# Two-layer graph network on one core: the one-hot window of a 512-edge batch is 64 nodes wide instead of 128

### What does this kernel compute?

```python
def _L0_gnn_ref(x, edge_index, edge_attr, eps, W1, b1, W2, b2):
    msg = jax.nn.relu(x[src] + edge_attr)
    aggr = jax.ops.segment_sum(msg, dst, num_segments=N)
    z = (1.0 + eps) * x + aggr
    h = jax.nn.relu(z @ W1 + b1)
    return h @ W2 + b2

def _L1_gnn_ref(h, edge_feat, dist, src, dst, W1, b1, W2, b2, W3, b3):
    bf = jnp.exp(-gamma * (dist[:, None] - muk) ** 2)
    bf = _ssp(bf @ W1 + b1)
    bf = _ssp(bf @ W2 + b2)
    cut = _smooth_cutoff(dist)[:, None]
    msg = h[src] * edge_feat * bf * cut
    node_h = jax.ops.segment_prod(msg, dst, num_segments=N)
    return _ssp(node_h @ W3 + b3)

h = jnp.maximum(_layernorm(x, axis=-1), 0.0)
x = x + _L0_gnn_ref(h, edge_index, edge_attr_128, ...)
h = jnp.maximum(_layernorm(x, axis=-1), 0.0)
x = x + _L1_gnn_ref(h, edge_attr_128, edge_weight, src, dst, ...)
```

### What does the change do?

The window has 64 nodes (`WIDE`) in place of 128. The one-hot of a batch has four tiles of 64 columns, the products with it and the window are 64 columns wide, and a batch is sent edge by edge when it reaches beyond 64 nodes.

```diff
+WIDE = 64
@@
-    AW = NN + P + 1
+    AW = NN + WIDE + 1
@@
-        hot = [sb(f"hot{i}", [P, B]) for i in range(2)]
+        hot = [sb(f"hot{i}", [P, T * WIDE]) for i in range(2)]
@@
-        node_row, cap_column = bank[7][:, 0:P], bank[7][:, P:P + 1]
+        node_row, cap_column = bank[7][:, 0:WIDE], bank[7][:, WIDE:WIDE + 1]
@@ def one_hot(engine, tile, places):
-            return engine.tensor_tensor(rows(tile), node_row.unsqueeze(1).to_broadcast([P, T, P]),
-                                        places.rearrange("p a t -> p (a t)").unsqueeze(2).to_broadcast([P, T, P]), ALU.is_equal)
+            return engine.tensor_tensor(tile[:].rearrange("p (t n) -> p t n", t=T), node_row.unsqueeze(1).to_broadcast([P, T, WIDE]),
+                                        places.rearrange("p a t -> p (a t)").unsqueeze(2).to_broadcast([P, T, WIDE]), ALU.is_equal)
@@ TensorE, first stage
-                        last = nc.tensor.matmul(bank[6][:, k * P:(k + 1) * P], mb[k][:, t * P:(t + 1) * P],
-                                                hot[k][:, t * P:(t + 1) * P], start=(t == 0), stop=(t == T - 1))
+                        last = nc.tensor.matmul(bank[6][:, k * WIDE:(k + 1) * WIDE], mb[k][:, t * P:(t + 1) * P],
+                                                hot[k][:, t * WIDE:(t + 1) * WIDE], start=(t == 0), stop=(t == T - 1))
@@ TensorE, second stage
-                    window = bank[6][:, 0:P]
+                    window = bank[6][:, 0:WIDE]
@@
-                    nc.tensor.matmul(window, ones_bf[0:1, :], ones_bf[0:1, :], start=True, stop=False)
+                    nc.tensor.matmul(window, ones_bf[0:1, :], ones_bf[0:1, 0:WIDE], start=True, stop=False)
@@
-                                                hot[k][:, t * P:(t + 1) * P], start=False, stop=(t == T - 1))
+                                                hot[k][:, t * WIDE:(t + 1) * WIDE], start=False, stop=(t == T - 1))
@@ VectorE, which batches go edge by edge
-            V.scalar_tensor_tensor(bad, flat_place, float(P - 1), bad, ALU.is_gt, ALU.add).then_inc(bad_ready, 1)
+            V.scalar_tensor_tensor(bad, flat_place, float(WIDE - 1), bad, ALU.is_gt, ALU.add).then_inc(bad_ready, 1)
@@ def into_acc
-                    window(acc[:, bass.ds(first, P)]).then_inc(done, 1)
+                    window(acc[:, bass.ds(first, WIDE)]).then_inc(done, 1)
@@ first stage
-                        return V.tensor_tensor(columns, columns, bank[6][:, k * P:(k + 1) * P], ALU.add)
+                        return V.tensor_tensor(columns, columns, bank[6][:, k * WIDE:(k + 1) * WIDE], ALU.add)
@@ second stage
-                        return V.tensor_tensor(columns, columns, bank[6][:, 0:P], ALU.mult)
+                        return V.tensor_tensor(columns, columns, bank[6][:, 0:WIDE], ALU.mult)
```

More of the change, by code:

```diff
@@ L704, in _ @@
             dve.wait_ge(bad_read, 1)
-            V.tensor_copy(node_row, iota[:])
+            V.tensor_copy(node_row, iota[:, 0:WIDE])
             V.memset(cap_column, EXP_CAP)
@@ L709, in code_of @@
             def code_of(b):
-                return dve.value_load(code[0:1, bass.ds(b, 1)], min_val=0, max_val=AW - P)
+                return dve.value_load(code[0:1, bass.ds(b, 1)], min_val=0, max_val=AW - WIDE)
             def into_acc(first, ready, window, one_edge, done):
@@ L860, in _ @@
             dve.wait_ge(b_norm, NG)
-            link(V.tensor_copy(node_row, iota[:]))
+            link(V.tensor_copy(node_row, iota[:, 0:WIDE]))
             dve.wait_ge(acc_ones, NG)
```

### What did one profiled run look like?

How to read it: one execution, slowest core, us unless ns; L and a number is a source line. 1 busy time by engine, 2 the same in 40 slices (tenths; PEclk the granted TensorE clock), 3 DMA queues, 4 the chain that set the end, 5 groups by cost and what they waited for, 6 DMA issues and landing times.

```text
span 4444.1 us, 83771 instructions
## 1 busy us (share of the span) xinstructions
PE 3316.7 (75%) x19078; PEld 2432.7 (55%) x19078; DVE 3465.9 (78%) x5782; ACT 3009.5 (68%) x6621; POOL 3234.3 (73%) x3400
## 2 busy tenths in 40 slices
PE   3877777777777777777767777777777777777775
PEld 2555555545555445555436666666666666666663
DVE  7998888989988888888886666666666666666665
ACT  5877777777777777777675555555555555555555
POOL 2777777777777777777547777777777777777775
PEclk9999999999999999999988888888888888888888
DMA  5777777777777777777753333333333333333334
GB/s 196 207 209 207 208 208 207 208 208 208 209 209 207 206 207 208 207 208 208 188 191 107 104 104 104 107 105 105 104 104 106 105 105 105 106 104 106 105 104 151
DMA packets 372825, 705.97 MB, mean 159 GB/s; under 512 B 83216, under 2 KB 83344, under 8 KB 372768
## 3 DMA queue, kind: packets, MB, share of 16 engines
q1 hardware_dynamic: 265104, 482.27, 35.1%
q0 software_dynamic: 107664, 223.19, 21.6%
HBM read 569.86 MB, written 135.27 MB: 159 GB/s over the span
## 4 chain that ended last, share of the span: by engine, by line
POOL 71%; issue 23%; DVE 2%; DMA 1%; ACT 1%; PE 1%; SPq 0%; DVEq 0%; POOLq 0%; ACTq 0%
POOL gathered L330 70%; DMA gathered<-in_x_rows 1%; DVE stats L648 0%; DMA edges<-x_cols 0%; ACT message L384 0%; DVE mean_var L663 0%; DVE logs L737 0%; DVE logs L793 0%; DMA gathered<-h,src_i 0%; DMA h<-message 0%; POOL gathered L360 0%; PE bank L504 0%; DVE newton L657 0%; PE bank L530 0%; ACT logs L407 0%
## 5 line engine op out<-in xcount | busy, mean ns | idle before, releaser
L330 POOL DMA_INDIRECT gathered<-h,src_i x3328 | 3179.4, 955 | 1102.9 <-issue 1013.7
L480 ACT ACTIVATE start_rows<-gathered,cut_start 128x128 f32<-128x128 f32 x1664 | 648.5, 390 | 876.0 <-DMA gathered<-h,src_i 863.9
L504 PE MATMUL bank<-ident,message 128*128 128x128 f32 x3428 | 602.7, 305 | 274.9 <-DVE acc L755 216.1
L853 DVE TENSOR_TENSOR bank<-bank,edges 128x512 f32<-128x512 f32 x416 | 291.0, 700 | 589.9 <-PE bank L504 585.6
L504 PE MATMUL bank<-ident,start_rows 128*128 128x128 f32 x1664 | 323.5, 320 | 562.4 <-ACT message L482 562.2
L407 ACT ACTIVATE logs<-logs 128x1024 f32<-128x1024 f32 (+1 forms) x418 | 440.5, 1054 | 380.9 <-DVE logs L737 380.9
L530 PE MATMUL bank<-basis,w 128*128 128x512 f32 x832 | 470.2, 647 | 242.2 <-ACT basis L436 239.1
L482 ACT ACTIVATE message<-gathered,cut_rest 128x128 f32<-128x128 f32 x1664 | 641.9, 386 | 0.0
L504 PEld LDWEIGHTS bank<-ident,message 128*128 128x128 f32 x3428 | 436.7, 156 | 372.2 <-ACT message L412 305.5
L504 PEld LDWEIGHTS bank<-ident,start_rows 128*128 128x128 f32 x1664 | 198.4, 154 | 655.9 <-ACT message L482 463.0
L605 PE MATMUL bank<-hot,scan_rows 128*128 128x128 f32 x3328 | 548.1, 316 | 0.0
(11 more groups left out here) (105 smaller groups left out, 5092.6 us busy)
## 6 DMA issues: line engine op xcount, KB each, us to landing
spread<-in_dist_rows SPq DMA_DIRECT2D x416, 256.0 KB, 4.1
edges<-in_edge SPq DMA_DIRECT2D x416, 256.0 KB, 3.2
filtered_edges<-filtered SPq DMA_DIRECT2D x416, 256.0 KB, 2.3
edges<-filtered_edges SPq DMA_DIRECT2D x416, 256.0 KB, 2.6
gathered<-h,src_i POOLq DMA_INDIRECT x3328
h<-message SPq DMA_DIRECT2D x50, 256.0 KB, 2.1
gathered<-in_x_rows SPq DMA_DIRECT2D x25, 256.0 KB, 2.7
edges<-in_x_cols SPq DMA_DIRECT2D x25, 256.0 KB, 3.6
```

Source lines behind the costliest of these rows:

```text
L330: pool.indirect_dma_start(out=ga[b % 4][:, t * P:(t + 1) * P], out_offset=None, in_=table, in_offset=bass.IndirectOffsetOnAxis(ap=src_i[:, ...
L480: nc.scalar.activation(start_rows[k][:, t * P:(t + 1) * P], ga[u][:, t * P:(t + 1) * P], ACT.Copy, scale=cut_start[:, bass.ds(s * T + t, 1)])
L504: last = nc.tensor.transpose(out_bank[:, t * P:(t + 1) * P], tile_of(t), ident[:])
L853: V.tensor_tensor(bank[k][:], bank[k][:], eb[r][:], ALU.mult).then_inc(start_done, 1)
```

### How long did it take before?

| | |
|---|---|
| time, median of 3 runs | 4442.9 us (4440.0 to 4446.77) |
| the profiled execution: its time, its span | 4445.91 us, 4444.1 us |
| TensorE busy, its weight loads | 3316.7 us (75%), 2432.7 us (55%) |
| VectorE busy | 3465.9 us (78%) |
| ScalarE busy | 3009.5 us (68%) |
| GpSimd busy | 3234.3 us (73%) |
| chain that ended last | POOL 71%; issue 23%; DVE 2%; DMA 1%; ACT 1%; PE 1% |
| of it by line | POOL gathered L330 70% |

### Faster or slower?

The edit hardly moved the run time (+0.24%).

The changed kernel takes 4452.66 us (median of 17 runs, 4446.84 to 4458.77), the kernel before 4441.23 us (17 runs, 4438.02 to 4446.77). The ratio is 1.0024 with a 95% interval of 1.0017 to 1.0032: slower by 11.4 us, where a gain of 1 to 3 us was forecast. The profiled execution of the changed kernel has a time of 4449.59 us and a span of 4447.8 us; that is 3.7 us over the profiled execution before, less than the medians differ.

The account below looks back on a forecast made before the run. GpSimd's gathers were taken to bound both stages, 416 batches at some 5 us twice, unchanged; only the drains would shorten, by 1 to 3 us in all. Forecast 4441 us, between 4428 and 4453.

Parts of the forecast that it names:

- a gain of 1 to 3 us: Drain after the last gather of each stage: a few batches' latency shortened by some 0.5 us each, 1 to 3 us in all.
- GpSimd bounds both stages: Both stages: GpSimd waited 0.6 us in the whole run for VectorE to release a buffer, never for TensorE.
- no batch went edge by edge: Both stages: 512 edges cover about 30 nodes, so no batch beyond 64 nodes and no edge loops were counted.
- VectorE saved what was estimated: One-hot 0.41 us and window 0.21 us, 0.34 us less a batch, or 140 us of VectorE's time in each stage.
- it idled longer before a batch landed: Both stages: VectorE and TensorE only idle longer before the next batch lands, so their saved work is off the path.
- the count, the size and the rate of the gathers stay: Both stages: gathers unchanged, 416 batches at some 5 us twice, so none of the saved work lies on the path.
- VectorE's load as a possible reason: First-stage gathers, 959 ns against 945 ns: if VectorE's load slows them, part of some 20 us returns; faster 0.13.
- TensorE's clock: First stage: less work may lower the clock; a tenth of 416 batches slipping 1 us gives about 4485 us; slower 0.10.

### Why was the prediction wrong?

The prediction forecast a gain of 1 to 3 us, next to nothing: GpSimd's gathers of source rows set the time, and nothing in the change touches them. What was right: GpSimd bounds both stages in every trace, within a stage it waited for another engine's result for less than 2 us in a run, no batch went edge by edge, VectorE saved what was estimated (417 and 211 ns for the one-hot and the window, 0.33 us less a batch), and it idled longer before a batch landed, as was said. That 4452.66 us still lies at the upper end of the stated range, 4428 to 4453 us, owes to a small loss and not to the reasoning.

The step that failed is the sentence that the count, the size and the rate of the gathers stay, so that none of the change lies on the path. The rate did not stay. A gather of the first stage that begins while VectorE's message add is running (the add of gathered rows and edges, 0.69 us, both inputs in SBUF) stands still until the add has ended, and ends 0.82 us after it. What the first stage's gathers were busy for beyond their ordinary duration, a surplus that no wait shows, was 23.0 us before the change and 30.0 us after it, and in a second pair of traces, on one chip, 39.4 and 45.4 us. In these four traces 143 and 176 gathers were held, and 212 and 232.

This is the main cause of the 11.4 us. With the add's second input taken from PSUM (which leaves the edges out of the message) the long gathers vanish: the kernel before goes from 4456.25 to 4424.22 us, and the changed kernel takes 4424.23 us with the same edit, so that nothing is left of the difference. The changed kernel was not run without the edit on that chip; without it, it took 11.4 and 8 us more than the kernel before in the two comparisons there are.

The prediction came close to the cause: it saw 959 ns a gather in the first stage against 945 ns in the second, and named VectorE's load as a possible reason, but expected that a VectorE with less work could only give time back. With the add's second input in PSUM the gathers took 946 ns on average in the same window of the first stage (500 to 2000 us), so the 959 ns were the hold-ups. What counts is when one particular instruction runs, not how busy the engine is. VectorE was busy for 0.85 of the first stage's window in place of 0.90, and the gathers lost more.

The add was not moved by a VectorE that came free earlier, as was first supposed. The add waited for its rows to land, before the change and after it:

```profile
L745 DVE TENSOR_TENSOR message<-gathered,edges 128x512 f32<-128x512 f32 x416 | 287.9, 692 | 208.9 <-DMA gathered<-h,src_i 207.6 <-issue 0.3
...
L746 DVE TENSOR_TENSOR message<-gathered,edges 128x512 f32<-128x512 f32 x416 | 287.9, 692 | 265.0 <-DMA gathered<-h,src_i 264.4 <-issue 0.3
```

In 376 of the 416 batches before, and in 379 after, VectorE stood idle until the landing; part of what the change saved it went into this wait (207.6 and 264.4 us). The add began 3.14 us after the start of its batch's fourth gather before and 3.19 us after the change (medians), and so 0.61 and 0.56 us ahead of the next batch's third gather. A gather is held when it begins within 0.55 us behind the add's start, so a shift of 0.05 us towards it can bring more of them in.

The other danger that was named, TensorE's clock, did fall, though not where it was feared: 1.00 to 0.99 in the first stage, where no batch was seen to slip, and 0.83 to 0.77 in the second. Halving the columns of the f32 products with the one-hot saved next to nothing: 275 to 268 ns on average in the first stage (500 to 2000 us), where the clock hardly differs, and 318 to 321 ns in the second (2500 to 4200 us), at the lower clock. Each product has a weight load of its own, of the same size with either window. Behind the last gather, where TensorE lies on the path, the stretch at the lower clock was longer by 3.5 us in the first pair of traces and by 3.3 us in a second pair; with TensorE's part of the change alone (products of 64 columns from a one-hot of 128) it was longer by 4.4 us, with VectorE's part alone (a one-hot of 64, products of 128 columns) it was as before. The gain of 1 to 3 us that was forecast for this drain was a loss of that size. In the two kernels with the add's second input in PSUM the stretch still differs by 1.9 us (76.3 to 78.2 us), which their medians do not show. The clock is the smaller part, some 0 to 4 us.

Three things stay open. Why the rows landed 0.05 us later was not tried. How the loss divides is not settled: VectorE's part of the change alone held 245 gathers (surplus 42.6 us) and TensorE's part alone 212 (38.7 us), against 212 (39.4 us) without the change, which points at VectorE's part; but that is one trace each, the kernel before held 143 gathers in one trace and 212 in another, and by the medians either part cost some 4 us, with intervals from about 0 to 8 us. And the stretch between the stages was longer by 2.3 and 2.5 us after the change, but with neither part alone, and not with the add's second input in PSUM (92.1 us before, 91.1 us after).

### What carries over to other kernels?

When an engine sets the time by itself, look at the spread of its own instructions, not only at its waits: a mean of 961 ns over a median of 947 ns in the first stage was 23 us that no wait shows, 20 of them hold-ups. Find what the long ones have in common by what runs on the other engines at that moment, here an end at a fixed distance behind one VectorE instruction. A change beside the bottleneck can shift other engines' instructions against the bottleneck's, here by 0.05 us, and that can cost as easily as it can pay. An operand taken from PSUM in place of SBUF was worth 32 us here, in a kernel that leaves the edges out; the drains were expected to give 1 to 3 us.

### What did the runs show of the hardware?

A `tensor_tensor` of VectorE with both inputs in SBUF (0.69 us for 128x512 f32) holds up an indirect gather that GpSimd issues, until the instruction ends; the same instruction with one input in PSUM (0.69 us as well) does not. Over the whole first stage that is 23 to 45 us against 1.2 to 1.5 us. The order decides who is held. Gathers that began before the add, by as little as 0.01 us, kept their ordinary 0.94 us; and where a gather began within the first 0.04 us of the add (2 to 8 times in a trace), the gather was ordinary and the add took 0.73 to 0.77 us in place of 0.69 us. The Trainium skill says on the page "SBUF — State Buffer", section "Who interferes with whom", that a VectorE instruction with two SBUF inputs contends with a GpSimd instruction that reads SBUF, that this is an exclusive lock, and that the order of issue decides which of the two is blocked; these runs agree, where the gather is the instruction that reads SBUF (its row numbers lie there). The same section of the Trainium skill reports a `tensor_tensor` as not stalling a DMA; for these indirect gathers the measurement differs, and decides.

TensorE's granted clock over the second stage was 0.83 or 0.84 in the four traces with products of 128 columns, and 0.77 in the four with 64 columns.

The ordinary gather took 944 ns in some runs and 947 ns in others with either kernel, and the surplus of the kernel before was 23.0 us in one trace and 39.4 us in another: a pair of traces has to be compared by its own ordinary instruction. With the add's second input in PSUM the runs also spread less, 2.5 and 4.4 us from lowest to highest in five runs each, against 7.8 us in nine runs of the kernel before beside them; fewer runs spread less anyway, so that is a hint and no more.
